# Four edits to a two-layer FFN and state-space kernel: start of the second scan group, place of the heavy routing steps, how the routing scores are made, and the last output block

### Which function is being tuned?

```python
x = x + 0.5 * ffn(layernorm(x))
x = x + scan(layernorm(x))
x = x + 0.5 * ffn(layernorm(x))

def ffn(x):                                             # 2048 x 256
    queries = (x @ W_q).reshape(2, n, 64)
    routing = einsum('tnd,tdk->tnk', queries, keys)     # 64 keys on each of two sides
    sx, sy, ix, iy = top 8 of each side
    scores, pk = top_k(sx[:, :, None] + sy[:, None, :], 8)       # 8 of the 64 pairs
    indices = (ix * 64 + iy at pk), clamped to the 512 experts by the gather
    ew = silu(x . down_embed[indices]) * softmax(scores)
    return silu(x @ gate_w) * (x @ up_w) @ down_w + ew @ up_embed[indices]

def scan(u):                                            # Mamba-2 style
    z, xBC, dt = split(u @ W_in.T)
    xBC = silu(causal_conv(xBC, 4 taps))
    x, B, C = split(xBC); dt = softplus(dt + dt_bias); A = -exp(A_log)
    y = ssd_scan(x * dt, A * dt, B, C) + D_param * x
    return rmsnorm(y * silu(z)) * norm_w @ W_out.T
```

### What was edited?

Four edits. (1) The routing scores: before, TensorE made scores with the keys as the stationary operand (`raw_scores`, 512 columns), ScalarE copied them out (`rT`), and TensorE transposed the four tiles (`token_scores`). Now four products with the query tile as the stationary operand and the keys as the 128 moving columns give the scores token by token; ScalarE's copy is of the queries (`qblk`). (2) Parts 6 to 9 of the routing move from units 12 to 15 to units 14 to 17. (3) The first scan group: the transposes of the front of group 1, its step sizes and its first projection move in front of and behind the last accumulation of the first FFN, `weights_of(1, 0)` and `lo_of(1, 1)` move ahead of the last `finished`, `within` of the first tile goes ahead of `from_before` for that group, the wait for all of `x` moves behind it, and GpSimd's `scan_in` goes ahead of `inputs`. (4) The end of the second layer: the rest part of the last unit is made on VectorE, not GpSimd; the last accumulation signals after two of its four tiles, `finished` waits by halves, and the last output block is sent as two transfers of two tiles.

```diff
@@ -117,7 +117,7 @@
 
         TG = part("ffn", 2, BT)
         gu = part("ffn", 2, BT)
-        rT = part("ffn", BT)
+        qblk = part("ffn", BT)
         rtok = part("ffn", GT, P)
         sxy = sb("sxy", [P, 2, GT, TOPK])
         ixy = sb("ixy", [P, 2, GT, TOPK], u32)
@@ -228,9 +228,9 @@
         dve_done = sem("dve_done")
         passed = sem("passed")
         FFN_SEMS = {
-            "pe": ("hps", "qps", "rps", "rtps", "pps", "lps", "gps", "ups", "ecol", "gcol"),
-            "act": ("h", "q", "rT", "rtok", "exy", "tp", "tg", "guh", "coh"),
-            "dve": ("xn", "hl", "dxy", "exn", "w", "gu", "coef", "out"),
+            "pe": ("hps", "qps", "rtps", "pps", "lps", "gps", "ups", "ecol", "gcol"),
+            "act": ("h", "q", "qblk", "rtok", "exy", "tp", "tg", "guh", "coh"),
+            "dve": ("xn", "hl", "dxy", "exn", "w", "gu", "coef", "col_last", "out"),
             "pool": ("outer", "gul", "col")}
         ATT_SEMS = {
             "pe": ("hps", "pps", "dtps", "cums", "zps", "xps", "cbps", "segps", "ydps", "offps", "stps", "ytps", "ops"),
@@ -373,10 +373,13 @@
             for name in ("win", "wdt", "wz"):
                 load(name)
 
-            with sync.Fori(0, BLOCKS) as i:
+            with sync.Fori(0, BLOCKS - 1) as i:
                 sync.wait_ge(ffn_s[1]["out"], nth(i * GT + GT))
                 sync.dma_start(ov[:, ds(i * GT, GT), :], x[:, ds(i * GT, GT), :]).then_inc(out_sent, 16)
-            sync.wait_ge(out_sent, 16 * BLOCKS)
+            for t in (TILES - GT, TILES - GT // 2):
+                sync.wait_ge(ffn_s[1]["out"], nth(t + GT // 2))
+                sync.dma_start(ov[:, t:t + GT // 2, :], x[:, t:t + GT // 2, :]).then_inc(out_sent, 16)
+            sync.wait_ge(out_sent, 16 * (BLOCKS + 1))
 
 
         @block.vector
@@ -596,7 +599,7 @@
                 (hidden if kind == "F" else experts)(j, S, n)
 
 
-            PARTS = {6: (0,), 7: (1,), 8: (2,), 9: (3,), 10: (4,), 11: (5,), 12: (6,), 13: (7,), 14: (8,), 15: (9,)}
+            PARTS = {6: (0,), 7: (1,), 8: (2,), 9: (3,), 10: (4,), 11: (5,), 14: (6,), 15: (7,), 16: (8,), 17: (9,)}
 
             def ffn_block(i, S, more, L, first=None):
                 for u in range(START, NU + START * more):
@@ -609,14 +612,25 @@
                     if first:
                         first(u)
                 if not more:
-                    finished(i, S, L)
-
-            def finished(i, S, L):
+                    if L == 1:
+                        lo_of_last(i, S)
+                    finished(i, S, L, L == 1)
+
+            def lo_of_last(i, S):
+
+                n = EC - 1
+                dve.wait_ge(S["coh"], nth(i * EC + EC))
+                v.tensor_tensor(coefs[:, LO, n % 2, :], coef[:, n % 2, :], coefs[:, HI, n % 2, :].bitcast(fp32), ALU.subtract)\
+                    .then_inc(S["col_last"], 1)
+
+            def finished(i, S, L, halves=False):
                 for g in range(GT):
 
                     t = i * GT + g
                     if g == 0:
                         dve.wait_ge(S["ecol"], nth(i * EC + EC))
+                    if halves and g == GT // 2:
+                        dve.wait_ge(S["ecol"], nth(i * EC + EC + 1))
                     v.scalar_tensor_tensor(x[:, t, :], bank[4 + g // 2][:, DM * (g % 2):DM * (g % 2 + 1)], 0.25, x[:, t, :],
                                            ALU.mult, ALU.add).then_inc(S["out"], 1)
                 if L == 0 and i is not BLOCKS - 1:
@@ -659,6 +673,8 @@
                     normalized(AG, xn_a, AG, att_s["xn"])
                 else:
                     scan_in(1)
+                    weights_of(1, 0)
+                    lo_of(1, 1)
 
             def sizes2():
                 sizes0()
@@ -865,21 +881,23 @@
                     dve.wait_ge(S["hps"], nth(f))
                     normalized(f * AG, xn_a, AG, S["xn"])
                     norm()
-                weights_of(k, 0)
                 if prev:
+                    weights_of(k, 0)
                     norm()
                     from_before(k, b, q, 0, norm)
                 else:
+                    raw_dt(f)
                     from_before(k, b, q, 0)
                     sums_of(TILES - GT, GT, ffn_s[0]["out"])
                     ch.wait()
                 norm()
-                if front:
+                if front and prev:
                     lo_of(f, r)
                     norm()
                 scan_in(k + 1)
                 if front:
-                    raw_dt(f)
+                    if prev:
+                        raw_dt(f)
                     conv(f, r, 0, chains)
                 weights_of(k + 1, 1)
                 norm()
@@ -964,9 +982,8 @@
             def scores(i, S, part):
 
                 if part == 0:
-                    act.wait_ge(S["rps"], nth(i + 1))
                     act.wait_ge(S["rtps"], nth(i))
-                    s.activation(rT[:, :], bank[6][:, :], ACT.Copy).then_inc(S["rT"], 1)
+                    s.activation(qblk, qT[:, ds(i * BT, BT)], ACT.Copy).then_inc(S["qblk"], 1)
                 elif part == 1:
                     act.wait_ge(S["rtps"], nth(i + 1))
                     act.wait_ge(S["dxy"], nth(3 * i))
@@ -1024,9 +1041,8 @@
                     split_hi(SPLITS[3:])
                     wait_split(act, SPLITS[:3])
                 step(0, 0, S)
-                scores(0, S, 0)
+                scores(0, S, 1)
                 step(1, 0, S)
-                scores(0, S, 1)
                 step(2, 0, S)
                 scores(0, S, 2)
                 transposed_hi(2)
@@ -1155,12 +1171,17 @@
 
             def group(b, q, front, prev):
                 k, f, r = b * AG + 1, b + 1, 1 - q
-                if front:
+                if front and prev:
                     hi_of(f, r)
-                tokens(k + 1)
-                if front:
+                    tokens(k + 1)
                     sizes(f)
                     conv_in(f, r, 0)
+                elif front:
+                    sizes(f)
+                    conv_in(f, r, 0)
+                    tokens(k + 1)
+                else:
+                    tokens(k + 1)
                 exponents(k + 1, 1)
                 gate(k + 1, 1)
                 if front:
@@ -1198,6 +1219,7 @@
             chunk_decays(0, 0, True)
             exponents(1, 0, True)
             tokens(1)
+            hi_of(1, 1)
             group(0, 0, True, False)
             with act.Fori(0, GROUPS // 2 - 1) as j:
                 group(j * 2 + 1, 1, True, True)
@@ -1240,7 +1262,7 @@
                 gp.memset(hist[:, :, :], 0.0).then_inc(prep, 1)
                 gp.memset(state[:, :], 0.0).then_inc(prep, 1)
 
-            def ffn_block(i, S, more, first=False, late=(), front=None):
+            def ffn_block(i, S, more, first=False, late=(), front=None, last=False):
                 for u in range(NU):
                     if u:
                         lo(u - 1, i, S)
@@ -1252,7 +1274,8 @@
                         outer(i, S, (2 * u - 8, 2 * u - 7))
                     if more and u == NU - 1:
                         outer(i + 1, S, (0, 1))
-                lo(NU - 1, i, S)
+                if more or not last:
+                    lo(NU - 1, i, S)
                 if more:
                     outer(i + 1, S, (2, 3))
 
@@ -1273,7 +1296,7 @@
                 else:
                     with pool.Fori(1, BLOCKS - 1) as i:
                         ffn_block(i, ffn_s[L], True)
-                    ffn_block(BLOCKS - 1, ffn_s[L], False)
+                    ffn_block(BLOCKS - 1, ffn_s[L], False, last=True)
 
             def front_early(u):
 
@@ -1325,9 +1348,9 @@
                     inputs(k + 2, b + 1, 1 - q, 0)
 
             ffn(0)
-            inputs(1, 0, 0, 0)
             pool.wait_ge(ffn_s[0]["pps"], nth(BLOCKS * EC))
             scan_in(0, 0, (1,))
+            inputs(1, 0, 0, 0)
             group(0, 0, True, False)
             with pool.Fori(0, GROUPS // 2 - 1) as j:
                 group(j * 2 + 1, 1, True, True)
@@ -1389,9 +1412,8 @@
                 if L == 0:
                     pe.wait_ge(in_k, 16)
                 pe.wait_ge(S["q"], nth(4))
-                raw_scores(0, S)
+                token_scores(0, S, True)
                 products(1, 0, S, True)
-                token_scores(0, S)
                 products(2, 0, S, True)
                 if L == 0:
                     wait_split(pe, SPLITS[:4])
@@ -1421,7 +1443,7 @@
             def front_early(u):
 
                 if u == NU + 2:
-                    pe.wait_ge(ffn_s[0]["rT"], nth(BLOCKS))
+                    pe.wait_ge(ffn_s[0]["hl"], nth(BLOCKS * KD))
                     transposed(0, True)
                 elif u == NU + 4:
                     pe.wait_ge(w_lo["p"], 7)
@@ -1450,26 +1472,35 @@
                     pe.wait_ge(ffn_s[0]["coef"], nth(BLOCKS * EC))
                     pe.wait_ge(att_s["tz"], nth(1))
                     tokens(1, 0, 0, 0)
-
-            def raw_scores(i, S):
-
```

(49 more changed lines are left out.)

### What did one profiled run look like?

How to read it: one execution, slowest core, us unless ns; L and a number is a source line. 1 busy time by engine, 2 the same in 40 slices (tenths; PEclk the granted TensorE clock), 3 DMA queues, 4 the chain that set the end, 5 groups by cost and what they waited for, 6 DMA issues and landing times.

```text
span 733.7 us, 11945 instructions
## 1 busy us (share of the span) xinstructions
PE 658.1 (90%) x3728; PEld 535.9 (73%) x3728; DVE 558.6 (76%) x1421; ACT 326.4 (44%) x670; POOL 300.6 (41%) x214
## 2 busy tenths in 40 slices
PE   0678999999999988989898989989798999999996
PEld 0557888988889666757575756566587888889886
DVE  4998886797989567777696858785789895876931
ACT  3454423525336435454555555462353524325232
POOL 5255473545625614242323232322035553733632
PEclk9999999999999989999999999998999999999999
DMA  9101000000000000000000000000000000000000
GB/s 342 59 1 66 0 1 1 0 0 1 0 1 1 1 2 0 1 1 1 0 0 0 0 0 0 0 0 1 0 2 1 1 29 0 3 25 0 29 0 29
DMA packets 6276, 11.05 MB, mean 15 GB/s; under 512 B 737, under 2 KB 5089, under 8 KB 5857
## 3 DMA queue, kind: packets, MB, share of 16 engines
q1 hardware_dynamic: 6240, 10.62, 4.0%
HBM read 8.52 MB, written 2.10 MB: 14 GB/s over the span
## 4 chain that ended last, share of the span: by engine, by line
PE 54%; issue 18%; DVE 18%; POOL 7%; ACT 1%; SPq 1%; DVEq 1%; POOLq 0%; ACTq 0%
PE bank L1346 34%; PE bank L1481 15%; PE bank L1352 3%; POOL adiag L1298 3%; POOL work L1306 2%; DVE rs L419 1%; PE bank L1610 1%; POOL work L1310 1%; DVE equal L558 1%; DVE work L464 1%; DVE work L582 1%; DVE equal L555 1%; DVE work L560 1%; DVE workr L679 1%; DVE stats L459 1%
## 5 line engine op out<-in xcount | busy, mean ns | idle before, releaser
L1219 POOL TENSOR_TENSOR workr<-work,workr 128x512 fp32r<-128x512 f32 x64 | 90.4, 1414 | 171.4 <-ACT workr L950 171.4
L1481 PEld LDWEIGHTS bank<-wd,workr 128*128 128x128 f32 x768 | 99.7, 191 | 7.5 <-issue 2.3
L1481 PE MATMUL bank<-wd,workr 128*128 128x256 f32 x768 | 102.9, 283 | 1.6 <-DVE x L620 1.6
L1346 PE MATMUL bank<-workr,wg 128*128 (+1 forms) x384 | 103.0, 403 | 0.9 <-DVE work L582 0.9
L1346 PE MATMUL bank<-workr,wu 128*128 (+1 forms) x384 | 97.5, 389 | 0.0
L773 DVE SCALAR_TENSOR_TENSOR work<-work,small 128x256 f32<-128x256 f32 x120 | 82.9, 691 | 17.0 <-ACT hist L1099 15.1
L950 ACT ACTIVATE workr<-work 128x512 fp32r<-128x512 f32 x64 | 40.4, 631 | 123.6 <-DVE work L582 106.9
L1352 PE MATMUL bank<-cst,work 128*128 128x128 f32 (+1 forms) x400 | 63.6, 283 | 33.7 <-DVE work L464 24.9
L1352 PEld LDWEIGHTS bank<-cst,work 128*128 128x128 f32 (+1 forms) x400 | 47.4, 145 | 61.2 <-issue 43.3
L1346 PEld LDWEIGHTS bank<-workr,wu 128*128 128x128 f32 x384 | 72.1, 188 | 15.4
L1346 PE MATMUL bank<-workr 128*128 128x256 f32 (+2 forms) x432 | 75.6, 319 | 7.4 <-DVE workr L783 5.4
(11 more groups left out here) (147 smaller groups left out, 1181.8 us busy)
## 6 DMA issues: line engine op xcount, KB each, us to landing
x<-in_u SPq DMA_DIRECT2D x4, 512.0 KB, 6.6
out<-x SPq DMA_DIRECT2D x4, 512.0 KB, 3.0
work<-in_wu SPq DMA_DIRECT2D x1, 1024.0 KB, 5.6
work<-in_wg SPq DMA_DIRECT2D x1, 1024.0 KB, 7.6
work<-in_wd SPq DMA_DIRECT2D x1, 1024.0 KB, 11.6
work<-in_win SPq DMA_DIRECT2D x1, 640.0 KB, 3.5
work<-in_de SPq DMA_DIRECT2D x1, 512.0 KB, 11.0
work<-in_ue SPq DMA_DIRECT2D x1, 512.0 KB, 11.7
```

Source lines behind the costliest of these rows:

```text
L1219: gp.tensor_tensor(gus[:, LO, n % 2, :], gu[:, n % 2, :], gus[:, HI, n % 2, :].bitcast(fp32), ALU.subtract)\
L1346: last = nc.tensor.matmul(out, lhsT, rhs, start=n == 0, stop=n == len(pairs) - 1)
L1481: last = nc.tensor.matmul(o, lhsT, rhs, start=u % NU == 0 and m == 0 and g % 2 == 0, stop=u == NU - 1 and m == 2, skip_group_check=True)
```

### How long did it take before?

| | |
|---|---|
| median of 3 runs | 738.06 us (735.53 to 739.01) |
| profiled execution, own time | 735.64 us |
| profiled execution, span of the records | 733.7 us |
| TensorE matmul busy | 658.1 us, 90% of the span |
| VectorE busy | 558.6 us, 76% |
| ScalarE busy | 326.4 us, 44% |
| GpSimd busy | 300.6 us, 41% |
| mean granted TensorE clock | 0.976 |
| chain that ended last | TensorE 54%, issue 18%, VectorE 18%, GpSimd 7% |

### What was predicted before the run?

TensorE's own work bounds both layers' block loops; at the scan's start it waits, mostly for VectorE. Gains of 2.5, 1.5, 2.5 and 2 us sum to 8.5 us: 738.06 becomes about 729.5 us, likely 725.5 to 734.5.

### What happened to the run time?

Run time went down by 1.0%.

The changed kernel takes 728.91 us in the median of 12 runs (724.66 to 733.93), against 735.74 us for the kernel before in its 12 runs (733.28 to 739.01). The ratio is 0.9895, with a 95% interval of 0.9875 to 0.9915: 6 to 9 us faster. The profiled execution took 729.42 us.

A forecast was written before the change was run, and what follows sets the result against it.

The forecast's parts named there:

- Scores made per token: Routing scores, both layers: four products replace key product and transposes, saving about 0.5 us in each of six blocks, 2.5 us.
- End in halves: End of the second layer: GpSimd wait of 0.70 us goes, half the additions overlap the accumulation, smaller last transfer; 2 us.
- Heavy routing parts later: Late in the first layer: an accumulation's 1.57 us wait for `finished`, behind part 6, goes; 1.5 us, elsewhere no gain.
- Second group begun early: Start of the scan: step sizes and projection move beside the last accumulations, but VectorE's list bounds the group; 2.5 us.
- half of the gap: Second scan group: the part expected to be gained, 2.5 us, since VectorE's `gated` follows sums, norm and convolution left in place.
- the two rows that it named: Second scan group: TensorE waits 2.69 us for the transposed input's rest part, then needs 4.21 us for step sizes and projection.
- The risk: First scan group: TensorE waits for VectorE, its clock falls, later heavy parts delay VectorE; about 743 us, chance of slower 0.04.

### Why was the prediction right, and where it was not?

The forecast of 729.5 us, made of four gains that sum to 8.5 us, met 728.91 us. The main cause of the measured gain is that TensorE has less to do and less to wait for in the two FFN layers: with one edit put back at a time, the stretches of the traces give 1.8 us for the scores, 2.2 us for the end and 1.1 us for the heavy routing parts, 5.1 of the 7 to 8 us. These stretches repeat well (the last one took 160.94 to 161.0 us in five profiles); the totals alone would not carry the single figures, for the intervals overlap. That the time came out within 0.6 us is partly luck: the forecast was taken off a median of 738.06 us of three runs, and twelve runs of the kernel before have 735.74 us, so the gain itself was 6.8 us by the medians and 7.7 us by the ratio, and one of the four gains did not come as forecast.

*Scores made per token: 2.5 us forecast for six blocks, right in size, not in its place.* One piece of 1.05 us stands where 1.02 and 0.60 us stood; six times that difference would be 3.4 us, more than was counted. With the old scores put back alone the kernel was 2.6 us slower by the ratios. Its trace shows 0.84 us in the second layer, 0.54 us in the first and about 0.45 us at the start of the second layer, which was not counted. In the first block of the second layer the gain is lost to a longer wait for VectorE (0.98 for 0.56 us).

*End in halves: 2 us forecast, right.* With the old end put back alone the kernel was 2.1 us slower, and its last stretch 2.2 us longer: the 0.70 us wait for GpSimd is back, and the additions and the transfer of the last block again wait for the whole accumulation.

*Heavy routing parts later: 1.5 us forecast, right in mechanism, a third too large.* The wait of 1.57 us for the additions into `x` went. The forecast took all of it as gain. But near the end of the layer TensorE, now 1.8 us sooner, meets a rest part of GpSimd that comes only 0.45 us sooner, and waits 0.63 us for it. With the parts put back alone the stretch to the last accumulation was 1.1 us longer, too little for the total to show (ratio 0.9892 against 0.9895).

*Second group begun early: 2.5 us forecast; here the reasoning failed.* The forecast said that the step sizes and the projection move beside the last accumulations, and that VectorE's own list lets half of the gap through. The 2.5 us is not half of the two rows that it named (2.69 and 4.21 us). Nor did the row that it read for VectorE show that VectorE bounds the group: `gated`, the step that combines the products of a tile, had waited 0.62 us for TensorE there (268.90 us in the trace of before). After the change VectorE does bound it: where TensorE ran this group at full clock it waited 2.77 us for `gated`. Two kernels with and without the edit, both with extra products that nobody reads and at full clock there, needed 36.4 and 36.8 us for the group, and the edit costs 0.6 to 0.7 us in the stretch before it, where it put the transposes. The order of the list gained nothing.

What the forecast left out of its sum is the clock. TensorE still stood idle for 1.00 us and then ran 18 light products (8 and 256 columns), and in the trace of the changed kernel the granted clock was 0.50 from 252 to 268 us: 16 products took 3.52 us that take 1.90 us at the full clock. That group took 42.2 us, 2.4 us more than before. The risk was named, as part of the way to a slower kernel, but not priced in the sum. The Trainium skill, page "TensorE: Matmul & The Clock Gate", section "What's actually happening", says that the gate knows only half and full rate and follows how busy the engine has been; the rows at 1.90 and 3.52 us agree as to the half rate.

*Why the sum still came out.* In the profiled pair the loss of 2.4 us is made good elsewhere: the later scan groups and the start of the second FFN are 4.1 us shorter. About 0.45 us of that are the scores; in the rest the clock fell less often than in the trace of before (between 430 and 440 us its mean was 0.83 before and 1.00 after). Over the runs the mean granted clock is 0.9767 for the 28 runs of four kernels with the edit (standard error 0.0006) and 0.9738 for the 24 runs of two without it (0.0006); 0.0029 of 730 us is 2.1 us. Whether the early second group raises the clock is not shown, and three things speak against it. The four runs with filler products and the edit had a mean clock of 0.9752, and the four with filler and without the edit 0.9792. In the first group itself the four unfilled profiles with the edit have a mean clock of 0.79 and need 39.45 us, the two without it 0.79 and 39.37 us. And at full clock the edit takes no idle time away there: TensorE waits 1.00 and 2.77 us with it, against 1.51 and 2.69 us in the kernel before and 1.51 and 1.58 us with this edit alone put back. With the edit put back alone the kernel was 1.4 us slower, but the intervals (0.9887 to 0.9942 and 0.9875 to 0.9915) overlap. So some 2 us of the gain have no shown cause, and what decides in which run the clock falls stays open: of the four unfilled profiles with the edit two show a low clock from 252 to 268 us and two do not.

### What carries over to other kernels?

Price a reordering on the engine that bounds the stretch at equal clock, and then ask separately what TensorE does in the gap that is left: in two of four profiles one idle microsecond and the light products behind it were followed by a slow stretch that cost more than the wait. Where the kernels differ by 1% and the granted clock varies between runs, compare the same stretch of two traces, with its clock beside it, before believing a total. Choose which operand moves by the layout that the next step needs: the products themselves cost the same either way here (1.05 us with the keys moving, 1.02 us with the queries moving), but with the keys as 128 moving columns the scores come out token by token, and four transposes of 0.60 us fall away.

### What did the runs show of the hardware that was not expected?

The spread of the runs is mostly the clock. The 12 runs of the changed kernel have spans of 722.8 to 732.1 us, the shortest at a mean granted clock of 0.982 and the longest at 0.969; multiplied by its clock a span gives 709.8 us in the mean, with a standard error of 0.35 us (0.79 us for the spans themselves), and 715.6 (0.37) for 19 runs of the kernel before. The same product is 713.4 (0.4) with the old scores put back alone, 712.0 (0.65) with the old end, 710.4 (0.7) with the old start of the second group and 710.0 (0.8) with the heavy parts at their old units; the scores and the end come out largest in this way too. The product overcorrects wherever TensorE would have waited anyway, so it is an aid and no time.

VectorE and GpSimd held each other up where both read two operands from SBUF. In the timeline of VectorE and GpSimd of the changed kernel:

```profile
205.75 1.22 DVE L569 TENSOR_TENSOR equal<-work 128x1024 f32<-128x1024 f32 x1
207.00 1.30 POOL L1241 TENSOR_TENSOR workr<-work,workr 128x512 fp32r<-128x512 f32 x1 [2.46 <-ACT workr L968]
207.07 2.31 DVE L573 TENSOR_TENSOR work<-work,equal 128x1024 f32<-128x1024 f32 x1
```

The product of 1024 elements that began 0.07 us after GpSimd's subtraction took 2.31 us; one in undisturbed time takes 1.22 us, and the difference of 1.09 us is about what was left of the subtraction (1.23 us). The other way round, GpSimd's rest parts took 1569 ns in the mean with the heavy parts of the routing beside them, and 1417 ns with these put back to their old units. The Trainium skill, page "SBUF — State Buffer", section "Who interferes with whom", says that a VectorE instruction with two inputs in SBUF contends with a GpSimd instruction that reads SBUF, and that the order of issue decides which of them waits; this row agrees.
